# Cross attention: squares of the query units summed by ScalarE's accumulators

**Profiler page.** The page is one execution under the profiler, slowest core; times in us unless marked ns, Lnnn a source line. Parts: engine busy times, 40 slices in busy tenths (PEclk is TensorE's granted clock), DMA queues, the critical chain, the costliest instruction groups (busy, mean ns, idle before and its releaser), DMA issues. The chain is left out here.

```text
span 3725.8 us, 75241 instructions
## 1 busy us (share of the span) xinstructions
PE 3105.2 (83%) x22372; PEld 2161.6 (58%) x22372; DVE 2532.8 (68%) x7157; ACT 1888.6 (51%) x4257; POOL 1587.1 (43%) x1487
## 2 busy tenths in 40 slices
PE   7689899899898998998998969477667877769875
PEld 6547557567476575674765747255445555446665
DVE  4487687777876877778768746678778878833302
ACT  5455455455454554554545534266555666622233
POOL 0066566566665765666656620122333222312100
PEclk9799999999999999999999979788888888889988
DMA  1316436256164362561542630200000000034321
GB/s 40 126 44 102 77 75 102 60 89 106 45 100 82 72 96 69 84 109 43 98 83 46 102 73 27 93 8 2 8 8 8 8 8 2 4 108 130 106 78 40
DMA packets 605740, 238.43 MB, mean 64 GB/s; under 512 B 546906, under 2 KB 596578, under 8 KB 603618
## 3 DMA queue, kind: packets, MB, share of 16 engines
q1 hardware_dynamic: 605282, 232.96, 30.3%
HBM read 83.91 MB, written 12.58 MB: 26 GB/s over the span
## 5 line engine op out<-in xcount | busy, mean ns | idle before, releaser
L1042 DVE CUSTOM_DVE_ANT_0 cross_sc_sb<-ps,cross_mask_sb 128x512 f32<-128x512 f32 (+1 forms) x1024 | 575.3, 571 | 156.2 <-PE ps L810 135.3
L966 ACT ACTIVATE cross_sc_sb<-cross_sc_sb,cross_nmx_sb 128x1024 f32<-128x1024 f32 (+1 forms) x512 | 493.8, 964 | 318.2 <-DVE cross_nmx_sb L1049 318.2
L856 PE MATMUL ps<-cross_pT_sb,cross_v_hi_sb 128*128 128x256 f16 (+1 forms) x3328 | 598.2, 273 | 21.0 <-DVE cross_pT_sb L1110 16.7
L856 PE MATMUL ps<-cross_pT_sb,cross_v_lo_sb 128*128 128x256 f16 (+1 forms) x1664 | 453.2, 272 | 0.0
L856 PEld LDWEIGHTS ps<-cross_pT_sb,cross_v_hi_sb 128*128 128x128 f16 (+1 forms) x3328 | 313.2, 100 | 122.8 <-DVE cross_pT_sb L1110 30.0
L810 PE MATMUL ps<-cross_kT_hi_sb,cross_qT_hi_sb 128*128 128x512 f16 (+1 forms) x1024 | 344.6, 337 | 11.5 <-DVE cross_mx_sb L1042 11.3
L1110 DVE TENSOR_TENSOR cross_pT_sb<-ps,cross_pT_sb 128x512 f16<-128x512 f32 (+1 forms) x512 | 249.2, 487 | 149.1 <-ACT cross_pT_sb L992 149.0
L810 PE MATMUL ps<-cross_kT_lo_sb,cross_qT_hi_sb 128*128 128x512 f16 (+1 forms) x1024 | 345.8, 338 | 0.0
L810 PE MATMUL ps<-cross_kT_hi_sb,cross_qT_lo_sb 128*128 128x512 f16 (+1 forms) x1024 | 343.0, 336 | 0.0
L746 POOL CAST cross_bq_sb<-cross_sc_sb 128x1024 f16<-128x1024 f32 x256 | 265.3, 1036 | 150.0 <-ACT cross_sc_sb L966 150.0
L992 ACT CAST cross_pT_sb<-ps 128x512 f16<-128x512 f32 (+1 forms) x512 | 212.1, 414 | 175.2 <-PE ps L829 175.0
(11 more groups left out here) (384 smaller groups left out, 8365.3 us busy)
## 6 DMA issues: line engine op xcount, KB each, us to landing
cross_ctxT_sb<-ctxT SPq DMA_DIRECT2D x8, 1601.0 KB, 6.7
memory_ctxT_sb<-ctxT SPq DMA_DIRECT2D x8, 1601.0 KB, 8.2
memory_ctx_sb<-ctx SPq DMA_DIRECT2D x8, 1536.0 KB
cross_bq_sb<-x_bq SPq DMA_DIRECT2D x8, 1024.0 KB, 4.7
cross_pT_sb<-cross_bq_sb SPq DMA_TRANSPOSE x344, 3.1
rows<-gla_xo_sb SPq DMA_DIRECT2D x8, 256.0 KB, 2.1
cross_xb_sb<-rows SPq DMA_DIRECT2D x8, 256.0 KB, 2.7
rows<-cross_xo_sb SPq DMA_DIRECT2D x8, 256.0 KB, 2.3
```

The source lines that it names most:

```text
L856: last = pe.matmul(bank(OB[m % 2])[:, 0:2 * P], v[vv][0:rows[e], e, g * HD:(g + 1) * HD], pT(m % 2, pp, e)[0:rows[e]].rearrange("p g s -> ...
L966: ins = act.activation(piece, piece, ACT.Exp, bias=nmx[:, n % 3:n % 3 + 1], accum_out=sums[:, n, part:part + 1])
L1042: dve.tensor_tensor_reduce(sc[n % 3][:, e0:e0 + w], bank(SB[x % 3])[:, 0:w], mask[:, st, e0:e0 + w], 1.0, -3.0e38, ALU.add, ALU.max, mx[:, ...
```

**Timings so far.**

| what | before |
|---|---|
| device time, median of 3 (lowest to highest) | 3727.44 us (3725.15 to 3731.76) |
| the profiled execution's own time, its span | 3727.84 us, 3725.8 us |
| busy over the span: PE, DVE, ACT, POOL | 3105.2, 2532.8, 1888.6, 1587.1 us |
| busy in 458 to 500 us (projection part of a sequence): PE, DVE, ACT, POOL | 37.20, 40.27, 23.71, 32.99 us of 42.00 |
| granted TensorE clock in that stretch | 1.00 of full speed |
| squares on ACT, sums on DVE (both kinds of units) | 168 each, medians 630 and 686 ns |

**Reference program.**

```python
q = (hidden_states @ Wq + bq).reshape(b, s, NH, HD).transpose(0, 2, 1, 3)          # 16 heads of 128
k = (encoder_hidden_states @ Wk + bk).reshape(b, se, NKV, HD).transpose(0, 2, 1, 3) # 4 heads of 128
...
def _rmsnorm(x, w, eps=EPS):
    var = jnp.mean(xf * xf, axis=-1, keepdims=True)       # over the 128 of each head
    return (xf * jax.lax.rsqrt(var + eps)).astype(x.dtype) * w
q = _rmsnorm(q, qn_w)
k = _rmsnorm(k, kn_w)
scores = jnp.einsum('bhsd,bhed->bhse', q, k) * scale      # then mask, softmax, probs @ v, @ Wo
```

**Modification.** For query units, ACT issues four squares of 128x128, one for each head, each with an accumulator that writes the head's sum into `msq`, in place of one square of 128x512. DVE's sum is left out for query units; DVE still waits for the squares and then only raises the semaphore `sum_made`. ACT waits in addition until the place in `msq` is free. Key units stay as they are.

```diff
                         if j >= 1:
                             act.wait_ge(sum_made, at(i, NORMED, j))
-                        act.activation(sq[0:m, :], raw[j % 3][0:m, :], ACT.Square).then_inc(sq_ready, 1)
+                        if kind == "k":
+                            act.activation(sq[0:m, :], raw[j % 3][0:m, :], ACT.Square).then_inc(sq_ready, 1)
+                        else:
+                            act.wait_ge(rr_ready, at(i, NORMED, j - 1))
+                            for g in range(NKV):
+                                last = act.activation(sq[:, g * P:(g + 1) * P], raw[j % 3][:, g * P:(g + 1) * P],
+                                                      ACT.Square, accum_out=msq[:, j % 2, g:g + 1])
+                            last.then_inc(sq_ready, 1)
...
                         dve.wait_ge(sq_ready, at(i, NORMED, j + 1))
                         if j >= 2:
                             dve.wait_ge(rr_ready, at(i, NORMED, j - 1))
-                        dve.tensor_reduce(msq[0:m, j % 2, :], sq[0:m, :].rearrange("p (g d) -> p g d", g=NKV), AX_X,
-                                          ALU.add).then_inc(sum_made, 1)
+                        if key:
+                            dve.tensor_reduce(msq[0:m, j % 2, :], sq[0:m, :].rearrange("p (g d) -> p g d", g=NKV),
+                                              AX_X, ALU.add).then_inc(sum_made, 1)
+                        else:
+                            dve.sem_inc(sum_made, 1)
                         dve.wait_ge(sum_made, at(i, NORMED, j + 1))
                         dve.tensor_scalar(msq[0:m, j % 2, :], msq[0:m, j % 2, :], 1.0 / HD, RMS_EPS,
                                           ALU.mult, ALU.add).then_inc(ms_ready, 1)
```

**Estimate beforehand.** DVE, busy 40.27 of 42 us, was taken to set the projection part's pace; 64 query units each 0.34 to 0.40 us later add 22 to 26 us, giving 3751 us, range 3741 to 3766 us.

**After the run.** Slower: a run takes 0.56% more time than it did.

The changed kernel took 3747.85 us (median of 5 runs, 3746.17 to 3749.69) beside 3727.44 us before (5 runs, 3722.73 to 3731.76): a ratio of 1.0056, with a 95% interval of 1.0041 to 1.007, or 20.4 us. Run again beside other runs of the kernel before, it gave 1.005 (1.0037 to 1.0064), or 17.7 us.

What follows compares the result with a forecast made beforehand.

Steps and rivals of the forecast that it cites:

- DVE has nothing to do in place of the sum: Query units, cross stage's projection part: removing the 0.69 us sum frees DVE only to wait for all four ACT squares.
- The multiply-add starts 0.34 us later, perhaps 0.4: Query units on DVE: multiply-add 1.72 us after the first square's start instead of 1.38 us; 64 units add 22 to 26 us.
- ACT's following copy: Projection part: ACT's copy of a turned unit after the squares, about 0.6 us, still finishes before DVE asks for it.
- The sum, 3751 us: Whole kernel: forecast time with 22 to 26 us added over 64 query units; range 3741 to 3766 us, chance of slower 0.93.
- The other side: Query units: squares every 0.27 us take 1.30 us, multiply-add level with before, about 3727 us; chance of no change 0.05.
- A square every 0.5 us: Query units on ACT: a pitch of 0.5 us between squares would instead bring about 3778 us; no separate chance given.

**Why the prediction held, and which of its steps did not.**

The changed kernel was forecast at 3751 us and took 3747.85 us, inside the range of 3741 to 3766 us: 20.4 us slower, a ratio of 1.0056 (1.0041 to 1.007). The cause in outline is the forecast one. The size of its one term is not, two larger losses were left out, and that the sum came out near is in good part luck.

**The main cause.** In the projection part DVE sets the pace and takes its work in a fixed order. For a query unit it now waits for four squares on ACT where it used to wait for one and sum it. The squares take 1.28 us instead of 0.63 us, and with the handover that is more than the 0.69 us of the sum that DVE is spared: DVE idles 0.86 us in each of 64 query units. That makes each 0.09 us longer, 6.0 us in all, and the work of ACT that follows the squares comes later at two other places: 3.8 us in the first key unit behind a query unit, 7.2 us at the end of the projection part, where PE is left idle and its clock stays low for longer. The two halves were measured apart. With the four squares on ACT and the sum left on DVE the kernel took 3773.55 us, 50.9 us more than before (1.0119 to 1.0155), though ACT had been busy only 23.71 of 42 us in this part. With the sum taken from DVE and nothing added to ACT (the means of the query units are then missing) it took 3710.13 us, 12.5 us less (0.9953 to 0.9976). The sum was worth removing, and ACT's longer answer took more than it gave. The two do not simply add up (50.9 - 12.5 = 38.4 us, not 20.4 us): with the sum alone gone the query units gave back 35.8 us, but 7.9 us of it were lost in later key units, where DVE then waited behind POOL's multiplies.

**DVE has nothing to do in place of the sum, and its next instruction waits for all four squares.** Right: the trace has 64 such waits, 54.9 us in all.

**The multiply-add starts 0.34 us later, perhaps 0.4, in each of 64 units: 22 to 26 us.** This term was mis-sized fourfold: it starts 0.08 us later, a query unit is 0.09 us longer, and all 64 cost 6.0 us. The price of a square with accumulator was taken from exponentials with a bias, 0.39 us from one to the next; the squares follow each other every 0.29 us. The four took 1.28 us to the end of the last read, not 1.66 us. The handover went the other way: 0.18 us from the last read to the multiply-add instead of 0.06 us. With the signal of DVE raised behind the multiply-add it was 0.03 us.

**ACT's following copy still finishes before DVE asks for it.** True inside the projection part for the copy that stood next: it ends at 479.93, and DVE comes at about 480.46. For what comes behind it, and at the end, this step failed. Once in a sequence the next work of ACT is the copy of a context piece, which had been ready 0.14 us before DVE came for it; now DVE waits 0.37 us, and the key unit takes 4.22 instead of 3.76 us: 3.8 us in 8 sequences. Behind the last query unit DVE has nothing to do ahead of the copied keys and waits for ACT's very next copy. The keys come later to PE, which idles 1.71 and 1.48 us instead of 1.61 and 1.15 us, 0.43 us more in a sequence or some 3.5 us in 8. The rest goes with the clock: from the last multiply-add to the first maximum it is 0.57 to 0.59 of 2.4 GHz on average in seven of eight sequences, where it was that low in two of eight before. That way is 7.9 us instead of 7.0 us on average, 7.2 us in 8 sequences (5.8 us in a second trace), about as much as all query units together. The Trainium skill, in "TensorE: Matmul & The Clock Gate", Part 1, has the clock follow how busy the array has recently been, with a phase that runs free of the kernel. The trace agrees: in the kernel before, with PE idle for 1.61 to 1.62 and 1.07 to 1.15 us ahead of it, this way took 6.67 us in one sequence and 7.67 us in another.

**The sum, 3751 us.** A term too large by 16 to 20 us met losses that were left out, 11.6 us by the trace of the stage and 14.4 us by the measured times, and so the sum came within some 3 us of the measured time. That is luck and not accuracy. With the first and the last two query units put back as before the kernel still took 11.7 us more than before (1.0026 to 1.0047), and with only these three changed 14.8 us (1.0024 to 1.0051). So the three edge units bring more than the 8 us of an equal share, but the two parts sum to 26.5 us, more than the whole, 17.7 us beside the second of them: the times alone do not settle the shares. By the length of the stage in the traces the three edge units account for 10.7 us and the five between for 3.9 us of 17.6 us.

**The other side: a square every 0.27 us brings the time back to 3727 us.** The squares came at nearly that rate, and the kernel was slower all the same, for the handover and the edges.

**A square every 0.5 us brings 3778 us.** By the forecast's own working it is 3 x 0.5 + 0.49 + 0.06 - 1.38 = 0.67 us in each of 64 units, 43 us, or 3770 us. No run tested it.

What stays open: a gap of 0.29 us on DVE in each of seven sequences, ahead of the first query unit, some 2 us in all. DVE waits there for nothing that the profile shows. It appears in the changed kernel and in the one with the sum left out, not in the others, and the work ahead of it is the same in all. Also open is how much of the longer low clock follows from PE's longer idle time and how much is phase; no run held PE busy there. With only the edge units changed PE idled ahead of the end just as long in most sequences, and the end took 58.45 us in 8 sequences beside 62.85 us: some 4 of the 7.2 us do not follow from the idle time at that place alone.

**What to carry to other kernels.**

An operation moved from the pacing engine to an idle one saves nothing if the pacing engine must wait for it in the same turn: compare the time to the answer before and after, and not the busy times. Then look at what the idle engine does next, above all where its results were ready by a tenth of a microsecond, and at the end of a phase, where PE waits: there 0.43 us more of idle time went with 0.9 us more on average, by a longer low clock. Where a price is taken from another stage, take it from the same function and operands, or carry both prices in the range.

**What the runs showed of the hardware.**

- ACT squares of 128x128 with an accumulator in SBUF start 0.29 to 0.31 us apart, of which the read of the accumulator takes about 0.1 us; exponentials of the same shape with a bias per partition are 0.39 us apart. One square of 128x512 took 0.63 us.
- A signal that DVE raises to itself between a wait and the next operation delays that operation by 0.15 us: 0.18 us instead of 0.03 us from the end of ACT's last read to the multiply-add. Raised behind it, the signal delayed the copy that follows by 0.10 us, so that only some 0.07 us a unit were gained.
- DVE and POOL exclude each other in some pairs of operations. DVE's split of 128x1024 with two inputs in SBUF took 2.04 us instead of 1.23 us where POOL's 128x512 multiply began 0.08 us ahead of it, and POOL's took 2.06 us instead of 1.04 us where DVE's began 0.07 us ahead. The one that begins first runs at its usual speed. The Trainium skill, in "SBUF — State Buffer", "Who interferes with whom", describes this as a port pair locked for a whole instruction; the trace agrees.
- Even the multiply-add of 128x4 on DVE waited for POOL's 128x512 operations with two inputs in SBUF. In three traces (before, changed, sum left out) each of the 98 that took over 0.22 us instead of 0.17 us began while such an operation ran and ended 0.02 to 0.03 us behind it.
- A collision of this kind undid a gain: with 4.5 us saved in the query units, DVE came to the split just behind POOL, and 6.9 us were lost there.
